# Decoder layer with a product-key expert stage: ranks of pair places computed on GpSimd, and the order of the key search changed

**Profile.** One profiled execution on the slowest core, in us unless ns is written; L12 is line 12 of the kernel. 1 busy time (PEld: TensorE's weight loads), 2 busy tenths in 40 slices (PEclk: granted clock), 3 DMA queues, 4 the chain that ended last, 5 costly groups with the idle time before them and its releaser, 6 DMA issues. The chain is left out here.

```text
span 518.3 us, 12724 instructions; the slowest of 8 cores (513.1 to 518.3 us)
## 1 busy us (share of the span) xinstructions
PE 478.3 (92%) x4671; PEld 405.5 (78%) x4671; DVE 454.2 (88%) x1591; ACT 347.4 (67%) x607; POOL 223.3 (43%) x266
## 2 busy tenths in 40 slices
PE   7979999999999999999999997794799999589997
PEld 5548788888888888888879976492797899489986
DVE  4767989999999999998989779999999999999970
ACT  1546888888888888888655562339846952973830
POOL 4068877777777777773443000100710440081010
PEclk9999999999999999999999887698599899969999
DMA  8333222222222222238199000000000000000000
GB/s 216 89 80 62 45 44 48 46 45 49 46 47 48 47 47 47 38 71 296 71 330 363 3 2 0 2 3 0 3 2 1 13 2 2 0 13 2 1 13 10
DMA packets 12682, 29.11 MB, mean 56 GB/s; under 512 B 4044, under 2 KB 6348, under 8 KB 11980
## 3 DMA queue, kind: packets, MB, share of 16 engines
q1 hardware_dynamic: 12620, 28.30, 20.6%
HBM read 18.72 MB, written 1.05 MB: 38 GB/s over the span
## 5 line engine op out<-in xcount | busy, mean ns | idle before, releaser
L316 PE MATMUL g_ps<-g_trig_r,b_uv 128*128 128x512 f32 x384 | 112.5, 401 | 0.0
L545 DVE CUSTOM_DVE_ANT_0 b_sx<-g_ps,b_odd 128x512 f32<-128x512 f32 x128 | 83.0, 686 | 14.8 <-ACT b_odd L445 13.5
L578 DVE TENSOR_TENSOR b_pT<-g_ps,b_pT 128x512 f16<-128x512 f32 x128 | 81.6, 679 | 0.8 <-ACT b_pT L456 0.8
L456 ACT CAST b_pT<-g_ps 128x512 f16<-128x512 f32 x128 | 68.8, 589 | 19.2 <-PE g_ps L327 19.1
L316 PEld LDWEIGHTS g_ps<-g_trig_r,b_uv 128*128 128x128 f32 x384 | 67.6, 188 | 11.0
L449 ACT ACTIVATE b_probs<-b_sx,b_nmax 128x1024 f32<-128x1024 f32 x64 | 74.2, 1160 | 1.1 <-DVE b_nmax L549 1.0
L327 PE MATMUL g_ps<-g_ident,b_probs 128*128 128x128 f32 x512 | 68.6, 277 | 0.4 <-DVE b_pT L578 0.3
L2054 POOL TENSOR_TENSOR g_bench<-g_room,g_bench 128x512 f32<-128x512 f32 x24 | 30.9, 1323 | 84.0 <-ACT g_bench L1893 84.0
L1752 PE MATMUL f_ps_h<-g_xrT,g_dn 128*128 128x128 f32 x512 | 60.6, 280 | 1.2 <-ACT g_room L1880 1.1
L1752 PEld LDWEIGHTS f_ps_h<-g_xrT,g_dn 128*128 128x128 f32 x512 | 59.4, 196 | 2.3 <-ACT g_room L1880 1.8
L327 PEld LDWEIGHTS g_ps<-g_ident,b_probs 128*128 128x128 f32 x512 | 54.9, 140 | 1.9 <-ACT b_probs L449 1.7
(11 more groups left out here) (240 smaller groups left out, 929.0 us busy)
## 6 DMA issues: line engine op xcount, KB each, us to landing
g_ks<-g_room SPq DMA_DIRECT2D x64, 64.0 KB, 2.4
g_dn<-in_f_dnT_dram SPq DMA_DIRECT2D x1, 4096.0 KB, 18.5
g_up<-in_f_up_dram SPq DMA_DIRECT2D x1, 4096.0 KB, 29.3
g_qv<-g_km SPq DMA_DIRECT2D x64, 32.0 KB
g_bench<-in_f_wqT_dram SPq DMA_DIRECT2D x1, 2048.0 KB, 8.9
g_room<-in_cross_dram SPq DMA_DIRECT2D x1, 2005.0 KB, 8.4
a_x<-in_x_dram SPq DMA_DIRECT2D x4, 256.0 KB, 6.4
g_qu<-g_xrT SPq DMA_DIRECT2D x32, 32.0 KB, 2.0
```

The costliest lines, as they stand in the source:

```text
L316: nc.tensor.matmul(ps_s[:, s % 2, w, :], uv[:, u, pu, w, q], trig_r[:, pt, w, :], start=(n == 0), stop=False)
L456: nc.scalar.copy(pT[:, s % RING, 0, 4 * g:4 * g + 4, :], ps_t[:, g, :].rearrange("p (j n) -> p j n", j=4)).then_inc(hi_done, 1)
L545: nc.vector.tensor_tensor_reduce(out=sx[:, s % 2, n * PAIRS:(n + 1) * PAIRS], in0=ps_s[:, s % 2, 0, :], in1=odd[:, s % 2, :], scale=SCALE, ...
L578: nc.vector.tensor_tensor(pT[:, s % RING, 1, keys_of, :], ps_t[:, g, :].rearrange("p (j n) -> p j n", j=4), pT[:, s % RING, 0, keys_of, :] ...
```

**Old kernel.**

| | us |
|---|---|
| median of 3 runs (519.72 to 524.3) | 520.05 |
| the profiled execution | 520.04 |
| its span on the slowest core (core 4) | 518.3 |
| spans of the other cores | 513.1 to 516.7 |
| VectorE busy | 454.2 |
| TensorE matmul busy | 478.3 |
| ScalarE busy | 347.4 |
| GpSimd busy | 223.3 |

**Computes.**

```python
def _L0_ffn_ref(x, norm_w, wq, keys, expert_down, expert_up):
    HEADS, DIM_KEY, K, NUM_KEYS = 8, 128, 16, 64
    B, T, D = x.shape
    inv = jax.lax.rsqrt(jnp.mean(x * x, axis=-1, keepdims=True) + EPS)
    x_norm = x * inv * norm_w
    q = (x_norm @ wq).reshape(B, T, HEADS, 2, DIM_KEY)
    sim = jnp.einsum('bthpd,hkpd->pbthk', q, keys)
    s1, i1 = jax.lax.top_k(sim[0], K)
    s2, i2 = jax.lax.top_k(sim[1], K)
    all_idx = (i1[..., :, None] * NUM_KEYS + i2[..., None, :]).reshape(B, T, HEADS, K * K)
    all_scores = (s1[..., :, None] + s2[..., None, :]).reshape(B, T, HEADS, K * K)
    final_scores, pk = jax.lax.top_k(all_scores, K)
    final_idx = jnp.take_along_axis(all_idx, pk, axis=-1)
    wd = expert_down[final_idx]
    wu = expert_up[final_idx]
    hidden = jnp.einsum('btd,bthkd->bthk', x_norm, wd)
    hidden = jax.nn.gelu(hidden, approximate=False)
    hidden = hidden * jax.nn.relu(final_scores)
    return jnp.einsum('bthk,bthkd->btd', hidden, wu)
```

**Modification.** GpSimd computes the two ranks of each pair place for tiles 0 to 2, with eight operations (`ranks_by_pool`) in place of five on VectorE; VectorE keeps the shift, and does the ranks of tile 3 itself. Meanwhile VectorE does the next tile's first maxima and the first 6 of its 16 groups' positions, which before stood behind the lookup; then it waits for `ranks_ready`. Of the other ten groups nine now come between the lookup and the row numbers and one behind them; before, 6 groups stood ahead of the row numbers, one behind them and nine at the start of the next tile. GpSimd's products 4 to 7 of tiles 0 to 2 wait for the next tile's pair sums.

```diff
--- before.py
+++ after.py
@@ -987,22 +987,15 @@
     return last
 
 
-def ranks_of_pairs(nc, then, cand, val, cf, ab, val_ready, most, unit, per_unit):
-
-    TS, STT = nc.vector.tensor_scalar, nc.vector.scalar_tensor_tensor
-    ci, cg = cf[:, 6, :].bitcast(U32), cf[:, 7, :].bitcast(U32)
-
-    def ranks_first(v):
-
-        return v.rearrange("p (h k) -> p k h", k=FK)
-
-    civ = ci.rearrange("p (h k) -> p h k", k=FK)
+def positions_of_pairs(nc, then, cand, val, cf, val_ready, places_ready, most, unit, per_unit):
+
+    civ = cf[:, 6, :].bitcast(U32).rearrange("p (h k) -> p h k", k=FK)
     nc.vector.max(most, val[:, :, 0])
     for h in range(FH):
         nc.vector.max_index(civ[:, h, 0:8], val[:, h, 0:8], cand[:, h, :])
         last = nc.vector.match_replace(cand[:, h, :], val[:, h, 0:8], cand[:, h, :], LOW)
     then(last, carry=True)
-    TS(unit, most[:, 0:1], SCORE_UNIT, SCORE_LEAST, ALU.mult, ALU.max)
+    nc.vector.tensor_scalar(unit, most[:, 0:1], SCORE_UNIT, SCORE_LEAST, ALU.mult, ALU.max)
     for h in range(FH):
         last = nc.vector.max(val[:, h, 8:16], cand[:, h, :])
     then(last, carry=True)
@@ -1012,11 +1005,42 @@
         if h == 0:
             last.then_inc(val_ready, 1)
     then(last)
+    nc.vector.tensor_scalar(cf[:, 7, :].bitcast(U32), cf[:, 6, :].bitcast(U32), 3, None, ALU.logical_shift_right).then_inc(places_ready, 1)
+
+
+def ranks_by_pool(nc, after, cf, ab):
+
+    TS, TT = nc.gpsimd.tensor_scalar, nc.gpsimd.tensor_tensor
+    ci, cg = cf[:, 6, :].bitcast(U32), cf[:, 7, :].bitcast(U32)
+
+    def ranks_first(v):
+
+        return v.rearrange("p (h k) -> p k h", k=FK)
+
+    g1, over, eights, eight, place = (cf[:, n, :] for n in range(5))
+    first, second = (ab[:, n, :].rearrange("p (k h) -> p k h", h=FH) for n in range(2))
+    TS(g1, cg, -1.0, 0.0, ALU.add, ALU.max)
+    TS(over, ci, -float(NP0 + NP1), 0.0, ALU.add, ALU.max)
+    TS(eights, cg, -8.0, None, ALU.mult)
+    TS(eight, cg, 1.0, 8.0, ALU.is_equal, ALU.mult)
+    after(TS(place, ci, float(NP0 + NP1), None, ALU.min))
+    TT(first, ranks_first(g1), ranks_first(over), ALU.add)
+    after(TT(eights, eights, eight, ALU.add))
+    return TT(second, ranks_first(place), ranks_first(eights), ALU.add)
+
+
+def ranks_of_pairs(nc, then, cf, ab):
+
+    TS, STT = nc.vector.tensor_scalar, nc.vector.scalar_tensor_tensor
+    ci, cg = cf[:, 6, :].bitcast(U32), cf[:, 7, :].bitcast(U32)
+
+    def ranks_first(v):
+
+        return v.rearrange("p (h k) -> p k h", k=FK)
 
     g1, own, rest = (cf[:, n, :] for n in range(3))
     first, second = (ab[:, n, :].rearrange("p (k h) -> p k h", h=FH) for n in range(2))
     g1_v, own_v, rest_v, ci_v = (ranks_first(v) for v in (g1, own, rest, ci))
-    then(TS(cg, ci, 3, None, ALU.logical_shift_right))
     TS(g1, cg, -1.0, 0.0, ALU.add, ALU.max)
     then(STT(out=own, in0=ci, scalar=float(NP0), in1=ci, op0=ALU.is_lt, op1=ALU.mult))
     then(STT(out=first, in0=ci_v, scalar=-float(NP0 + NP1 - FK // 2), in1=g1_v, op0=ALU.add, op1=ALU.max))
@@ -1691,6 +1715,9 @@
         act_rows = sem("f_act_rows")
         topf_copied = sem("f_topf_copied")
         val_ready = sem("f_val_ready")
+        sums_made = sem("f_sums_made")
+        places_ready = sem("f_places_ready")
+        ranks_ready = sem("f_ranks_ready")
         spart_steps = sem("f_spart_steps")
         spart_ready = sem("f_spart_ready")
         y_ready = sem("f_y_ready")
@@ -1698,8 +1725,9 @@
 
 
         NH, NW = NC // 4, P // 16
-        BEFORE_NUMBERS, EARLY, BY_COPY = 6, 7, 2
+        BEFORE_RANKS, BEFORE_NUMBERS, EARLY, BY_COPY = 6, 15, 16, 2
         BEFORE_PICKS, BEFORE_LAST_PICKS = 8, 3
+        BEFORE_SUMS = 4
         LAST_TURNS = ((20, (0, 1)), (23, (2, 3)), (30, (4,)), (31, (5,)), (NC, (6, 7)))
         last_w = sim.rearrange("p g k -> p (g k)")
         WPARTS = 2
@@ -1931,7 +1959,6 @@
             def positions(t):
 
                 if t > 0:
-                    then(positions_of_best(nc, top, topi, sim, range(EARLY, GS)), carry=True)
                     then(next_keys(nc, top, sim), carry=True)
                     positions_of_next(nc, top, topi, sim).then_inc(sim_used, 1)
 
@@ -2009,13 +2036,22 @@
                 positions(t)
                 if t > 0:
 
-                    then(pair_sums(nc, top, cand), carry=True)
+                    pair_sums(nc, top, cand).then_inc(sums_made, 1)
+                    dve.wait_ge(sums_made, t)
+                    nc.vector.memset(spare[:, :], 0.0)
                     then(best_sums(nc, cand, val), carry=True)
-                ranks_of_pairs(nc, then, cand, val, cf, ab, val_ready, most[:, :], unit[:, t:t + 1], per_unit[:, t:t + 1])
+                positions_of_pairs(nc, then, cand, val, cf, val_ready, places_ready, most[:, :], unit[:, t:t + 1], per_unit[:, t:t + 1])
+                if t + 1 < QTILES:
+                    dve.wait_ge(topf_copied, t + 1)
+                    first_keys(t + 1)
+                    positions_of_best(nc, top, topi, sim, range(BEFORE_RANKS))
+                    dve.wait_ge(ranks_ready, t + 1)
+                else:
+                    dve.wait_ge(places_ready, QTILES)
+                    ranks_of_pairs(nc, then, cf, ab)
                 look_up(t)
                 if t + 1 < QTILES:
-                    first_keys(t + 1)
-                    positions_of_best(nc, top, topi, sim, range(BEFORE_NUMBERS))
+                    positions_of_best(nc, top, topi, sim, range(BEFORE_RANKS, BEFORE_NUMBERS))
                 numbers(t)
                 if t + 1 < QTILES:
                     positions_of_best(nc, top, topi, sim, range(BEFORE_NUMBERS, EARLY))
@@ -2045,9 +2081,16 @@
                 after(copy(spart[:, 0, :], score[:, :]))
                 TT(spart[:, 1, :], score[:, :], spart[:, 0, :], ALU.subtract).then_inc(spart_ready, 1)
 
+            def ranks(t):
+                pool.wait_ge(places_ready, t + 1)
+                ranks_by_pool(nc, after, cf, ab).then_inc(ranks_ready, 1)
+
             def product(t, groups):
                 pool.wait_ge(gel_done, t * NH + NH)
                 for g in groups:
+                    if t < QTILES - 1 and g == BEFORE_SUMS:
+
+                        pool.wait_ge(sums_made, t + 1)
                     pool.wait_ge(w_copied, t * NW + g + 1)
                     toks = slice(g * P // NW, (g + 1) * P // NW)
                     if t < QTILES - 1:
@@ -2059,6 +2102,8 @@
                 if t > 0:
                     product(t - 1, range(NW))
                 score_parts(t)
+                if t + 1 < QTILES:
+                    ranks(t)
             pool.wait_ge(rows_ready, QTILES * (TH - 1))
             product(QTILES - 1, range(BY_COPY))
```

**Forecast.** VectorE, busy almost without a break, and a second loop beside it both bound the expert stage; VectorE's savings mostly turn into waiting for picks, leaving 520.05 - 0.3 = 519.7 us, range 517.8 to 521.8 us.

**Outcome.** The kernel now needs 1.2% more time.

| | before | after |
|---|---|---|
| median of 7 runs each, us | 520.05 | 530.11 |
| lowest, us | 519.09 | 523.44 |
| the profiled execution, us | 520.04 | 523.44 |
| spans of the eight cores, us | 513.1 to 518.3 | 517.0 to 521.7 |
| ratio | | 1.012 (95% interval 1.0073 to 1.0167) |

The kernel is 1.2% slower by the ratio.

A forecast was written before the change was run, and what follows sets the result against it.

The forecast's parts named there:

- the step: Expert stage, tile 0: nine pairs of moved positions, 3.5 us, ahead of the row numbers make them about 1.8 us later.
- the loop of ScalarE's rows: Second loop beside VectorE, slack about 3.5 us in tile 2; with tile 0's delay, tile 1's row numbers come 1.4 us late.
- GpSimd's eight rank operations: Ranks on GpSimd: 0.4 to 0.8 us each, 3.5 to 5.5 us, against 4.5 us of key search on VectorE.
- the way to slower that it named: Rank operations nearer 0.9 us, VectorE waiting 1.5 to 2 us per tile before the lookup: 522 us; over 1% slower, chance 0.04.
- The products' wait for the pair sums: GpSimd's last four products held about 1 us in tile 1 and 0.8 in tile 2, still ending near 464.9 us.
- the forecast gain in all: End of the stage: only the 0.3 us that the last pick waited for the lookup is saved, giving 519.7 us.
- the five rank operations gone: VectorE, three tiles: the operations after the shift go away, saving 1.7 us a tile, 5.1 in all.
- a little back on the last product: GpSimd: in exchange for the wait, the last product is not stretched by the pair sums; no separate size given.

**Why the prediction was wrong.**

The prediction was no change, 519.7 us; measured was a ratio of 1.012 to the kernel before (1.0073 to 1.0167), about 6 us more, of which the traces show 5.0 us in the expert stage.

**The main cause: in tile 0 the later lookup stops TensorE in the middle of its hidden matmuls.** In the first tile the pick transposes stand behind four of the eight groups of hidden matmuls, in the other tiles behind all eight. VectorE now searches the next tile's keys ahead of the lookup, so the lookup comes 5.0 us later; TensorE stands for 3.30 and 1.33 us, its second half of hidden matmuls is late, so are ScalarE's gelus, and ScalarE's rows, which stand behind the gelus, begin 22.8 in place of 15.0 us after the first gelu. With only the picks of tile 0 and their copies moved behind all eight groups, and VectorE and GpSimd in the changed order, the rows began at 15.4 us, the expert stage took 179.0 us against 185.5 us with the change and 180.5 us before, and the whole kernel 0.9944 of the time before (0.9873 to 1.0015). With tile 0 alone changed the stage took 187.6 us.

**Where the step failed.** The prediction said that tile 0's row numbers (the numbers of the dense matrix's rows, made from the picks) would be 1.8 us late, and that this delay would run on through the loop of ScalarE's rows, weight copies, products and the next tile's hidden matmuls. Both the size and the path were wrong. The numbers came 4.0 us late, not 1.8. And in tile 0 they don't start that loop: before the change they were ready 3.7 us ahead of ScalarE's rows, which followed the last gelu. With the numbers of tile 0 3.4 us late, but the lookup in time, the rows began at 14.95 us as before; with the numbers 4.0 us late and the picks moved behind all hidden matmuls, 0.4 us later than before. What delayed the loop by 7.8 us was the wait of TensorE for the lookup, and with it the gelus, which the prediction put at nothing. These terms were missing, read on core 2:

- The key search reads scores that ScalarE copies behind its first gelu, and waited 2.30 us for them. Before, the rank operations and the first part of the lookup filled this time. The delay of the lookup is 2.3 for that wait, plus 4.5 for the search of 16 maxima and 6 positions, less 1.75 for the rank operations gone: 5.05 us; the timelines give 6.20 - 1.16 = 5.04. The same wait makes the numbers 4 us late in place of 1.8.
- The order of TensorE's queue in tile 0, in which hidden matmuls stand behind the picks. A wait for the lookup there delays work that doesn't need it, by 4.63 us.
- The granted clock. It was 1.00 ahead of the break and 0.50 from within the second wait to 350.6 us; there the second picks took 1.89 us in place of 1.06, and the 64 hidden matmuls, some of them at the upper level again, 9.44 in place of 7.36 us: 2.9 of the 7.8 us lost on this core. In the kernel before and in the one with the lookup in time, without a break there, the 64 matmuls took 7.36 us. The page "TensorE: Matmul & The Clock Gate" of the Trainium skill (What's actually happening) says that the idle array falls back to the lower of two clock levels and gets the higher one by being busy. The trace agrees: the level fell within the second wait and rose again while the matmuls ran.

Summed on core 2, tile 0: 4.63 us of waits and 2.9 us of slower matmuls, 7.5 of the 7.8 us; the rest is in the gaps between.

**What the prediction had right.** GpSimd's eight rank operations take 5.1 us from the first's start to the last's end, within the 3.5 to 5.5 us forecast (eight at its 0.4 to 0.8 us each would be 3.2 to 6.4 us; they took 0.46 to 0.66 us), and VectorE waited 0.6 us for them in two of three tiles, within the 0 to 1 us forecast. So the way to slower that it named, rank operations of 0.9 us and waits of 1.5 to 2 us in each tile, did not come about. The products' wait for the pair sums was 0.90 and 1.04 us, forecast 1 and 0.8. That the later tiles gain held only in sign and not in size: with the ranks and lookup of tile 0 put back the stage took 178.6 us, 1.9 less than before, where the forecast gain in all was 0.3 us. By the whole time that run took 0.9949 of the time before, with an interval (0.9854 to 1.0043) that includes no change.

**Where the later tiles' gain came from.** The stretch from tile 1's rows to tile 2's, in which VectorE was full, fell from 45.9 to 43.95 us. Of these 1.9 us, 1.1 are the five rank operations gone, 1.75 us, less the wait of 0.6 us for GpSimd's ranks. The other 0.8 us come from the three pair sums of the next tile, which took 2.06 us in all before, the first two beside running products, and 1.28 us after, GpSimd waiting. The prediction took this wait for a cost, with a little back on the last product. In the new order VectorE reaches the pair sums earlier, and without the wait all three ran beside products and took 3.44 us; the stretch was 46.1 us then, no shorter than before. So the wait gave VectorE 2.2 us for 0.9 us of GpSimd's time, and without it the offload gained nothing in this stretch.

The page "SBUF — State Buffer" of the Trainium skill (Who interferes with whom) says that a VectorE instruction with two SBUF inputs and a GpSimd instruction that reads SBUF contend for a shared port pair, one being held until the other's instruction ends. The trace agrees: the pair sum of 448 elements took 0.61 us alone, and 1.69 us beside products of 1.3 us each.

**What the runs rule out.** GpSimd's ranks are not what made tile 0's lookup late in the changed kernel: they were done 1.6 us ahead of it. They would be late enough by themselves, though: with the lookup put ahead of the key search and GpSimd's ranks kept, the stage took 182.1 us, 3.5 more than with VectorE's ranks put back as well. The run that moved the picks moved both TensorE's transposes and ScalarE's copies of them, so the share of each is not shown. The stretch from tile 0's rows to tile 1's is 0.8 us shorter after the change: VectorE, which went from one tile's work to the next without a wait before, had 1.47 us to spare there, waiting for the picks, so the rest of the loop set the stretch, as it does from tile 2 to 3 with the same 42.35 us.

**What to carry to other kernels.**

When work is moved ahead of a result, look up where every consumer of that result stands in its own engine's queue, tile by tile, and what its start really follows: a first tile with another order can turn a delay that is hidden everywhere else into a stop of unrelated matmuls, and the stop can cost again through the clock of what follows it. Ask also what the moved work itself waits for in its new place. Making an engine with slack wait while a full engine does operations with two inputs can be worth more than the wait: here 2.2 us for 0.9. That gain is measured against the run without the wait; against the kernel before, it was 0.8 us, as the new order had made the sums slower.

**What was not expected of the hardware.**

- A break of 3.3 us in matmuls came with slower matmuls behind it on all eight cores: 64 hidden matmuls took 7.87 to 9.49 us in place of 7.36. On seven of them a second break of 1.3 us followed after 1 us of work; on core 3 the picks between were slow already, 1.89 us, and the second break was 0.51 us. With the lookup ahead of the key search the breaks were 0.9 to 1.8 us and 1.3 us on five cores, where the matmuls kept 7.36 us, and 2.0 us and 1.3 us on three, where they took 8.3 to 8.5 us.
- The pair sum of 64 elements suffers as much as the one of 448: 1.28 us beside GpSimd's products and 0.21 us without, 1.07 us more, against 1.69 and 0.61, 1.08 us more. The sum of 128 elements took only 0.32 us in the kernel before though products were running.
